# Expert groups of a mixture-of-experts layer: the gathered rows transposed by DMAs in place of TensorE

### What is the reference?

```python
x = x + xattn(layernorm(x), ctx, ctx)              # x, ctx: (64, 128, 256) f32
h = layernorm(x).reshape(8192, 256)
logits = h @ router_w.T                            # 8 experts
topk_logits, topk_idx = top_k(logits, 2)
probs = softmax(topk_logits)
hmid = gelu(einsum('th,efh->etf', h, w1) + b1)     # 512 hidden
y = einsum('etf,ehf->eth', hmid, w2) + b2
x = x + einsum('eth,te->th', y, combine)           # combine: probs at topk_idx
```

### Which lines change?

SyncE, which issued nothing in the expert rounds, waits for a group's two tiles and issues two transposing DMAs from the row buffers to `xT`, 128 rows by 512 f16 each. `xT` has three buffers in place of two, and a semaphore each. A buffer is written again when the first product of the group three before it is done. TensorE's transposes, ScalarE's copy and the f16 identity go.

```diff
-L_TR, L_G1, L_G2 = 2, 3, 4
+XRING = 3
+L_G1, L_G2 = 3, 4
...
-        xT = [flat[:, 2 * FC * GROUP + j * 512:2 * FC * GROUP + (j + 1) * 512].bitcast(F16) for j in range(2)]
+        xT = [flat[:, 2 * FC * GROUP + j * 512:2 * FC * GROUP + (j + 1) * 512].bitcast(F16) for j in range(XRING)]
...
             sp.dma_start(b2_all, b2.rearrange("e (o h) -> o (e h)", o=1).to_broadcast([P, EXPERTS * DIM])).then_inc(r_b2, 16)
+            sp.wait_ge(r_owner, 1)
+
+            def transpose(i, k, n, rnd):
+                if live(i, k, 0, ALL):
+                    g, r, rx = i + k, k % LANES, k % XRING
+                    landed_rows, used = n * 32 + k // LANES * 32 + 32, g * 2 - 2 * (XRING - 1)
+                    if not isinstance(i, int):
+                        sp.lower_val(landed_rows)
+                        sp.lower_val(used)
+                    sp.wait_ge(r_owner, 1)
+                    sp.wait_ge(x_rows_in[r], landed_rows)
+                    after(sp, x_hid, used)
+                    for s in range(SUB):
+                        sp.dma_start_transpose(xT[rx].rearrange("p (c t) -> p c t", c=2 * HC)[:, :, s * P:(s + 1) * P],
+                                               row_buf[r * SUB + s][:, XN:XN + DIM].bitcast(F16)).then_inc(x_xT[rx], 16)
+            expert_steps(sp, transpose)
...
-                    pool.wait_ge(x_tr, g + 1)
+                    pool.wait_ge(x_xT[g % XRING], 32 * (g // XRING + 1))
...
-                    pe.wait_ge(x_xT, g + 1)
+                    rx = (k - L_G1) % XRING
+                    pe.wait_ge(x_xT[rx], n * (32 * LANES // XRING) + (k - L_G1) // XRING * 32 + 32)
...
-                if live(i, k, L_TR, ALL):
-                    g, r = i + k - L_TR, (k - L_TR) % LANES
-                    pe.wait_ge(x_rows_in[r], n * 32 + (k - L_TR) // LANES * 32 + 32)
-                    after(pe, x_xT, g)
-                    bank = psum[:, 0, :].bitcast(F16)
-                    for c in range(2 * HC):
-                        for s in range(SUB):
-                            mm = pe.transpose(bank[:, (c * SUB + s) * P:(c * SUB + s + 1) * P],
-                                              row_buf[r * SUB + s][:, XN:XN + DIM].bitcast(F16)[:, c * P:(c + 1) * P], ident16[:])
-                    mm.then_inc(x_tr, 1)
...
-                if live(i, k, L_TR, ALL):
-                    g, r2 = i + k - L_TR, (k - L_TR) % 2
-                    act.wait_ge(x_tr, g + 1)
-                    after(act, x_hid, g * 2 - 2)
-                    act.activation(xT[r2], psum[:, 0, :].bitcast(F16), ACT.Copy).then_inc(x_xT, 1)
```

More of the change, by code:

```diff
@@ L170, in xattn_ffn @@
         ident = sb("ident", [P, P])
-        ident16 = sb("ident16", [P, P], F16)
         before = sb("before", [P, P], F16)
@@ L342, in xattn_ffn @@
         x_out = sems("x_out", LANES)
-        x_tr = sem("x_tr")
-        x_xT = sem("x_xT")
+        x_xT = sems("x_xT", XRING)
         x_hid = sem("x_hid")
@@ L457, in _ @@
             pool.memset(ident[:], 0.0).then_inc(s_zero, 1)
-            pool.memset(ident16[:], 0.0).then_inc(s_zero, 1)
             pool.memset(before[:], 0.0).then_inc(s_zero, 1)
-            pool.wait_ge(s_zero, 3)
-            for mat in (ident, ident16):
+            pool.wait_ge(s_zero, 2)
+            for mat in (ident,):
                 pool.affine_select(out=mat[:], in_=mat[:], pattern=[[-1, P]], compare_op=ALU.not_equal, fill=1.0,
@@ L695, in group @@
                             for px, pw in ((0, 0), (1, 0), (0, 1)):
-                                mm = pe.matmul(h, w1T[pw][:, f, c, bass.ds(e * P, P)], xT[r2][:, (px * HC + c) * GROUP:(px * HC + c + 1) * GROUP],
+                                mm = pe.matmul(h, w1T[pw][:, f, c, bass.ds(e * P, P)], xT[rx][:, (px * HC + c) * GROUP:(px * HC + c + 1) * GROUP],
                                                start=(c == 0 and px == 0 and pw == 0), stop=(c == HC - 1 and pw == 1))
```

### Where does the old version spend its time?

The page is one execution under the profiler, slowest core; times in us unless marked ns, Lnnn a source line. Parts: engine busy times, 40 slices in busy tenths (PEclk is TensorE's granted clock), DMA queues, the critical chain, the costliest instruction groups (busy, mean ns, idle before and its releaser), DMA issues. The chain is left out here.

```text
span 779.1 us, 21687 instructions
## 1 busy us (share of the span) xinstructions
PE 713.4 (92%) x5803; PEld 623.0 (80%) x5804; DVE 579.0 (74%) x1369; ACT 411.5 (53%) x724; POOL 533.2 (68%) x690
## 2 busy tenths in 40 slices
PE   5998998999998354999999999999889999999995
PEld 4776776888887253999999999989769999999994
DVE  5998997999998467866767677466567676776764
ACT  4999995677776402444444444234334444544441
POOL 4665997888886207577777777637677777777763
PEclk9999999999998556999999999889999999999998
DMA  6885553558896704456455555524455444444430
GB/s 218 252 262 185 163 173 123 162 183 290 282 296 219 271 0 126 137 153 197 152 188 167 184 176 177 163 69 134 128 156 157 145 137 131 142 133 143 126 111 1
DMA packets 73496, 128.80 MB, mean 165 GB/s; under 512 B 9563, under 2 KB 46436, under 8 KB 73328
## 3 DMA queue, kind: packets, MB, share of 16 engines
q0 software_dynamic: 23104, 68.43, 29.1%
q1 hardware_dynamic: 50352, 59.87, 23.9%
HBM read 86.18 MB, written 47.59 MB: 172 GB/s over the span
## 5 line engine op out<-in xcount | busy, mean ns | idle before, releaser
L1074 ACT ACTIVATE work<-psum,b1T 128x256 f32<-128x256 f32 x312 | 131.0, 471 | 258.9 <-PE psum L696 258.9
L696 PE MATMUL psum<-work,w1T_high 128*128 128x256 f16 x1248 | 212.9, 276 | 2.8 <-ACT work L1082 2.8
L719 PE MATMUL psum<-w2T_high,slots 128*128 x1248 | 210.0, 274 | 0.9 <-issue 0.9
L696 PE MATMUL psum<-work,w1T_low 128*128 128x256 f16 x624 | 172.1, 276 | 0.0
L719 PE MATMUL psum<-w2T_low,slots 128*128 x624 | 170.7, 274 | 0.0
L960 DVE CAST slots<-work 128x512 f16<-128x512 f32 x156 | 71.3, 457 | 110.6 <-ACT work L1074 109.7
L696 PEld LDWEIGHTS psum<-work,w1T_high 128*128 x1248 | 123.3, 99 | 18.7 <-issue 3.3
L719 PEld LDWEIGHTS psum<-w2T_high,slots 128*128 128x128 f16 x1248 | 119.2, 98 | 14.5 <-issue 1.6
L529 POOL DMA_INDIRECT slots<-rows_first,slots x86 | 91.0, 1058 | 54.5 <-DVE slots L921 28.6
L554 POOL DMA_INDIRECT rows_second<-slots x78 | 82.1, 1053 | 55.5 <-issue 32.4
L962 DVE TENSOR_TENSOR slots<-work,slots 128x512 f16<-128x512 f32 x156 | 109.3, 701 | 5.4
(11 more groups left out here) (126 smaller groups left out, 1103.3 us busy)
## 6 DMA issues: line engine op xcount, KB each, us to landing
rows_first<-slots SPq DMA_DIRECT2D x32, 514.0 KB, 4.7
work<-in_ctx SPq DMA_DIRECT2D x64, 256.0 KB, 3.8
slots<-in_x SPq DMA_DIRECT2D x32, 256.0 KB, 3.8
work<-in_L_ffn_w SPq DMA_DIRECT2D x32, 256.0 KB, 2.8
work<-in_x SPq DMA_DIRECT2D x32, 256.0 KB, 3.0
slots<-rows_first,slots POOLq DMA_INDIRECT x86, 3.6
rows_second<-slots POOLq DMA_INDIRECT x78
slots<-rows_second,slots POOLq DMA_INDIRECT x78, 3.6
```

The source lines that it names most:

```text
L696: mm = pe.matmul(h, w1T[pw][:, f, c, bass.ds(e * P, P)], xT[r2][:, (px * HC + c) * GROUP:(px * HC + c + 1) * GROUP], start=(c == 0 and px ...
L719: mm = pe.matmul(y, act16[r2][pa][:, f * GROUP + s * P:f * GROUP + (s + 1) * P], w2T[pw][:, f, bass.ds(e * DIM, DIM)], start=(f == 0 and p ...
L1074: last = act.activation(act32[r2][:, f * GROUP:(f + 1) * GROUP], psum[:, 2 + 2 * r2 + f // 2, (f % 2) * GROUP:(f % 2 + 1) * GROUP], ACT.Ge ...
```

### How fast was the old version?

| what | us |
|---|---|
| median of 3 runs | 781.61 (780.39 to 781.66) |
| the profiled execution | 780.87 |
| its span | 779.1 |
| TensorE busy (matmul) | 713.4 (92%) |
| GpSimd busy | 533.2 (68%) |
| ScalarE busy | 411.5 (53%) |
| L707, 624 transposes on TensorE, busy | 48.1 |
| L1082, 78 copies on ScalarE, busy | 79.9 |

### What happened to the run time?

Change in run time: +2.5%.

| kernel | median, us | lowest to highest | ratio to before (95%) |
|---|---|---|---|
| before | 781.54 | 779.75 to 783.14 | |
| after | 801.96 | 795.53 to 807.26 | 1.0254 (1.0218 to 1.0291) |

The change made the kernel slower by 20 us. The profiled execution of after took 797.15 us, with a span of 795.1 us (the time from the first instruction to the last), so it lies at the fast end of a wide scatter.

The account below looks back on a forecast made before the run. TensorE was taken to bound the expert rounds; steps falling from 5.69 to 5.35 us, about 0.33 us x 78, would save 26 us. Predicted 757 us, range 742 to 836, faster 0.55.

Parts of the forecast that it names:

- What bounds, and what is removed: Expert rounds: TensorE bounds; the transposes take 0.45 us of each 5.69 us step, 35 us at most over 78 steps.
- The step that would remain: Expert rounds: a step of 5.35 us, over TensorE's 5.24, because GpSimd's own period is 5.21 us.
- That the transposes would be in time: Between gather and first product: two 128 KB transposing DMAs fit into some 5.8 us left of three steps' 15.7 us.
- The microsecond or two put for the start: At the start and between the two expert rounds: a microsecond or two lost to the transposing DMAs.
- The strongest way to the other side: DMA engines: 256-byte packets hold them 3.8 us a step beside 2.6 in use; step 6.4, kernel 836 us; slower 0.40.
- the 26 of the forecast: Both expert rounds: about 0.33 us saved in each of 78 steps, 26 us in all.

### Why was the prediction wrong?

**The main cause.** Moving the transposes to DMAs took 0.45 us a step (one group through TensorE) off the busiest engine and put two DMA issues and a landing, about 6 to 7 us, on the path from one group's sum over its store and the next gather to the first product three steps later. Three steps of 5.24 us no longer hold that path, so TensorE waited: 53.7 us in the two rounds against 17.9 before, 46.5 of them for the transposing DMA. With one step more of lookahead (a step more between a group's gather and its products; the deepened kernel, below), and the same DMAs, the kernel takes 764.79 us and not 801.96; with that lookahead and TensorE's transposes, as before the change, it takes 778.74 (780.68 without, timed beside it). The changed work is therefore the cheaper one; the pipeline was too short for it.

**What bounds, and what is removed: right.** The transposes were said to cost 5.69 - 5.24 = 0.45 us of each step. In the deepened kernel the chain of waits shows two products of 2.62 us one after the other and nothing between them, and from 620 to 740 us its step is 5.24 us. (The range reached down to 742 us, though 35 us at most can't bring 781.6 below 746.6.)

**The step that would remain: not borne out.** A step of 5.35 us was forecast, since GpSimd needs 5.21 us for its four DMAs and small waits of two engines at one period would add up. The deepened kernel's means over long stretches, 5.30 and 5.36, look like it, but by luck: GpSimd has the same work there, and from 620 to 740 us, where no stall falls, the step is 5.24. The means are raised by a few stalls (2.3 us of TensorE's time from 600 to 620 us, 0.7 from 360 to 380). The changed kernel runs at 6.07 us a step in the first round and 5.72 in the second.

**That the transposes would be in time: the step that failed.** Into the 15.7 us of three steps, from a group's second product to the first product of the group five later, the forecast put 1.1 us for the sum, 5.2 for two stores and two gathers and 3.6 for the last gather to land. It expected the two transposing DMAs to fit into the 5.8 us left, because plain loads of 256 KB land in 3 to 4 us. Three passes of the changed kernel's second round (first products from 726.73, 749.88 and 772.97 us) show what it took:

| part of the path | forecast, us | measured, us |
|---|---|---|
| end of the second product to GpSimd's first store (the sum) | 1.1 | 2.4, 2.5, 2.4 |
| from there to the issue of the last gather | 5.2 | 3.9, 3.9, 4.1 |
| from that issue until SyncE starts behind its landing | 3.6 | 5.0, 4.2, 4.6 |
| first issue of a transpose to the landing of the second | 5.8 left | 6.1, 6.9, 6.5 |
| from there to the first matmul | none | 0.2, 0.2, 0.1 |
| whole path | 15.7 | 17.6, 17.7, 17.7 |

So the transposes alone were over what was left (6.0 to 7.2 us in seven passes), and the sum and the landing were put too low as well. Only stores and gathers took less, as the forecast counted the last gather's issue in the 5.2 and again in the 3.6. The microsecond or two put for the start was too low too: TensorE's first two waits there are 13.2 and 5.9 us, against 9.0, 1.3 and 1.6 before.

Issuing the first transpose as soon as its own tile had landed, with the same traffic, brought the kernel to 778.69 us; plain DMAs of the same bytes, which leave the transposing out, with 0.50 us an issue in place of 1.24 and 4.2 to 4.4 us to the landing in place of 4.8 to 6.0, to 772.22 us. Time on this path turns into kernel time, and even a plain DMA there is dear. GpSimd adds to it: at 5.21 us a step it can hardly catch up a late step, and in other passes of the chain its DMAs of two or more steps stand back to back, from 608 to 618 us for one. How much of the loss this makes was not measured by itself, nor why the gathers land later than before.

**The strongest way to the other side: right direction, wrong mechanism.** It was that packets of 256 bytes at 59 ns each fill the DMA engines and end at 836 us. There are such packets: 84,864 more, 544 a transpose. But by the page they took (37.4% of 795.1 us - 23.9% of 779.1 us) x 16 / 84,864 = 21 ns each, about 1.4 us a step, not 3.8. The gathers and stores beside them, 23,104 packets in both kernels, held the engines for 44 us more (34.1% of 795.1 - 29.1% of 779.1), another 0.6 us a step. The same traffic beside TensorE's transposes, with no product waiting for it, costs 2 us (782.70 against 780.87 timed beside it), and the deepened kernel moves 233 GB/s in the first round where the changed one moves 209. Throughput was not the limit.

**What stays open.** The deepened kernel gains 16 us, not the 26 of the forecast, nor the 35 that 0.45 us in 78 steps would give. TensorE's waits rise from 17.9 us before to 30.5 in it, 13.2 of them in the first one at the very start (9.0 before), the rest mainly at the second group and at the seam between the two rounds, where nothing hides a transpose. These 12.6 us are the greater part of the 19 between 35 and 16; the rest is not assigned. Whether a still deeper pipeline would shorten the start and the seam wasn't tried.

### What carries over to other kernels?

Work that leaves the busiest engine for a DMA is paid for in latency: add issue and landing, measured beside the traffic that will be there, to the whole loop of dependences, and compare with the number of steps that the loop has. If it doesn't fit, the depth must be added together with the move (here one step: 801.96 us without, 764.79 with it). Latency and throughput can be told apart cheaply: run the traffic with nobody waiting for it, and deepen the pipeline with the traffic unchanged.

### What did the runs show of the hardware that was not expected?

- A transposing DMA of 128 KB from SBUF to SBUF took SyncE 1.24 us to issue (median of 156), a plain one of the same size 0.50 us. From the start of its issue the second of a pair landed in 4.8 to 6.0 us (seven passes), the plain one in 4.2 to 4.4 (five). The transposes held the DMA engines for 37.4% of 795.1 - 23.9% of 779.1 = 111 us, the plain ones for 31.9% of 773.2 - 186 = 60 us. The Trainium skill (Advanced Engine Details and Errata, X-Bar Transpose (TRN2)) says that transposing DMAs are as fast as regular ones on this chip; for transfers of this size the runs differ from that, in issue, engine time and landing, and the measurement decides.
- A high share of busy DMA engines is not their limit. From 340 to 440 us the share was 0.87 in the changed kernel, where TensorE waited, and 0.97 with 233 GB/s for 209 in the deepened one, where it hardly did. In short stretches the share of the changed kernel is over 1 (1.60 from 350 to 352 us), so it isn't a fraction of what can be moved.
- A stall can be paid twice. In the changed kernel TensorE waited 2.03 us for a transposing DMA until 343.80 us, and in the 3 us from 343 the granted clock was 0.65 on the mean, 0.50 (the lower of its two levels) from 344 to 346. Not every stall was followed by this: from 600 to 740 us TensorE waited too, at a clock of 1.00. The windows around the first (stretch, us, busy time of PE, PEld, DVE, ACT and POOL with instructions, clock, DMA share, GB/s):

```profile
340.00:343.00 3.00, 1.76 (x17) 1.34 (x14) 2.63 (x6) 0.00 (x0) 2.11 (x3) 1.00 0.81 145
343.00:346.00 3.00, 2.20 (x11) 1.57 (x12) 0.00 (x0) 0.00 (x0) 2.39 (x3) 0.65 0.81 175
346.00:348.00 2.00, 2.00 (x15) 1.50 (x13) 0.54 (x1) 0.84 (x2) 1.56 (x2) 0.67 1.04 298
348.00:350.00 2.00, 2.00 (x21) 1.79 (x19) 1.56 (x4) 0.84 (x2) 0.98 (x1) 1.00 0.83 213
```

From 346 to 348 us, at a mean clock of 0.67, TensorE ran 15 matmuls, from 348 to 350 us, at 1.00, 21.
